# Mixed inputs for the first keys, no filler before the first projections, and another order of waits and loads

### What is the reference?

```python
xx = concatenate([zeros_like(x[:, :1]), x[:, :-1]], axis=1)      # the token before; x is layernormed
xk = x * time_mix_k + xx * (1.0 - time_mix_k)                    # xv, xr likewise
k = einsum('btc,dc->btd', xk, W_key)                             # v, r likewise
y = _wkv(w, time_first, k, v)                                    # scan over t, kept stable by a running maximum
x = x + einsum('btc,dc->btd', sigmoid(r) * y, W_output)

# second block, per step, on the layernormed x
r = decay * r + c * c;  inp = (x * r) @ Wi.T + bi                # c is the context
gate = sigmoid(inp @ Wg.T + bg)
state = tanh((gate * state + (1 - gate) * inp) @ A.T + inp @ Bm.T)
out = state @ Wo.T + bo
# third block: down(silu(gate(x)) * up(x)), weights rounded to ternary, activations to 8 bits
```

### What was edited?

The leading nine fillers and the filler after the first transposes go. The first chunk's keys are made from mixed tokens (`xkT`, four VectorE operations by halves) with the plain `wk`, in bank `ps_x`; the scaled key weights are still made, later in the lists, for the chunks after. The evacuation of the first transposed tokens is cut into two halves and stands first on ScalarE. `wk` is loaded from ScalarE's queue, and the second chunk's tokens are queued ahead of `wr`. The first chunk's `weigh` moves from GpSimd to VectorE, and ScalarE evacuates the values after the exponentials. In `step`, ScalarE waits for `pe_rec` first and then, in the steps that have such a wait, for `s_ring`; before it was the other way round.

```diff
@@ -215,6 +215,7 @@
                           for n, w in (("st", 6), ("mv", 2), ("ve", 1), ("rs", 1)))
 
         xnT = sb("xnT", [P, H, B + T * B])
+        xk_now, xkT = (sb(n, [P, H, FIRST.n]) for n in ("xk_now", "xkT"))
         yT, ret, inp, tau, ginp = (pair(sb, n, [P, H, TOKMAX]) for n in ("yT", "ret", "inp", "tau", "ginp"))
 
 
@@ -252,6 +253,7 @@
         s_st, s_mv, s_ve, s_rs, s_xn = ([sem(f"{n}{k}") for k in range(3)]
                                         for n in ("s_st", "s_mv", "s_ve", "s_rs", "s_xn"))
 
+        s_xk_now, s_xkT, s_xnT_half = sems("s_xk_now", "s_xkT", "s_xnT_half")
         pe_xnT, s_xnT, s_unmix = sems("pe_xnT", "s_xnT", "s_unmix")
         s_w_now, s_w_before = ([sem(f"{n}_{i}") for i in "kvr"] for n in ("s_w_now", "s_w_before"))
         pe_kvr = sems("pe_k", "pe_v", "pe_r")
@@ -300,7 +302,7 @@
 
         def kvr_bank(s, i):
 
-            return (ps_a, ps_f, ps_gu[0])[i] if s.c == 0 else ps_a
+            return (ps_x, ps_f, ps_gu[0])[i] if s.c == 0 else ps_a
 
         def triples(first, n):
 
@@ -336,6 +338,10 @@
             eng.tensor_tensor(hb(num[s.set][:]), hb(fp[s.set][:]), hb(vseg[s.set][:, :, :, 1:s.seg]),
                                ALU.add).then_inc(s_num, 1)
 
+        def weighted(eng, s):
+            eng.tensor_tensor(hb(bvseg[s.set][:, :, :, 1:s.seg]), hb(bseg[s.set][:, :, :, 1:s.seg]),
+                              hb(vseg[s.set][:, :, :, 1:s.seg]), ALU.mult).then_inc(s_bv, 1)
+
         def quotient(eng, s):
             wait(eng, s_numg, s.c + 1)
             wait(eng, s_rec, recs(s.c + 1))
@@ -378,10 +384,9 @@
 
             load_x(CHUNKS[0])
             sp.dma_start(cols[:], cols_d).then_inc(ld_small, 16)
-            weight("wk", wk, wk_d)
             weight("wv", wv, wv_d)
+            load_x(CHUNKS[1])
             weight("wr", wr, wr_d)
-            load_x(CHUNKS[1])
             sp.dma_start(cin[:], ctx_d).then_inc(ld_ctx, 16)
             weight("wo", wo, wo_d)
             weight("a", a32, a_d)
@@ -484,8 +489,7 @@
             def weigh(s):
                 wait(pool, s_exp, 3 * s.c + 2)
                 wait(pool, s_kvr[1], s.c + 1)
-                pool.tensor_tensor(hb(bvseg[s.set][:, :, :, 1:s.seg]), hb(bseg[s.set][:, :, :, 1:s.seg]),
-                                   hb(vseg[s.set][:, :, :, 1:s.seg]), ALU.mult).then_inc(s_bv, 1)
+                weighted(pool, s)
 
             def gate_y(s):
 
@@ -507,7 +511,7 @@
 
             run(None, start=[
                 (rstd, FIRST, 0), (mix_weights_r, True), (mix_weights_r, False), (rstd, SECOND, 0),
-                (weigh, FIRST), (numerator, pool, FIRST), (gate_y, FIRST),
+                (numerator, pool, FIRST), (gate_y, FIRST),
                 (carry, FIRST, oseg, kseg, s_o, carried_o), (carry, FIRST, qseg, bseg, s_q, carried_q),
                 (carry, FIRST, pseg, bvseg, s_p, carried_p), (rstd, FIRST, 1),
                 (carry, FIRST, rseg, cseg, s_retr, carried_r),
@@ -527,15 +531,16 @@
 
         @block.scalar
         def _(act):
+            act.dma_start(wk[:], wk_d).then_inc(ld_w["wk"], 16)
             act.wait_ge(ld_small, 16)
             act.activation(wdec[:], cols[:, 0, :], ACT.Exp).then_inc(s_exp_w, 1)
             act.wait_ge(s_ident16, 1)
 
             def step(s, g):
                 k = g - s.first
+                wait(act, pe_rec, g + 1)
                 if g == 0 or g in RING_STEPS:
                     act.wait_ge(s_ring, ring_done(g))
-                wait(act, pe_rec, g + 1)
                 if g == T - 1:
                     state = states[s.p][:, :, k * B:(k + 1) * B]
                 else:
@@ -562,6 +567,10 @@
 
             def evac_norm(s):
                 wait(act, pe_xnT, s.c + 1)
+                if s is FIRST:
+                    act.activation(xnT[:, 0, B:B + s.end * B], halves(ps_a, s)[:, 0], ACT.Copy).then_inc(s_xnT_half, 1)
+                    act.activation(xnT[:, 1, B:B + s.end * B], halves(ps_a, s)[:, 1], ACT.Copy).then_inc(s_xnT, 1)
+                    return
                 act.activation(xnT[:, :, B + s.first * B:B + s.end * B], halves(ps_a, s), ACT.Copy)\
                     .then_inc(s_xnT, 1)
 
@@ -678,8 +687,8 @@
                                ACT.Identity, bias=nmagic16[:, 0:1]).then_inc(s_hqT[q], 1)
 
             run(step, start=[
-                (mix_weights_now, 0), (evac_norm, FIRST), (mix_weights_now, 1), (evac_k, FIRST),
-                (exp_decay, FIRST), (evac_v, FIRST), (exp_key, FIRST), (exp_bonus, FIRST), (denominator, FIRST),
+                (evac_norm, FIRST), (mix_weights_now, 1), (mix_weights_now, 0), (evac_k, FIRST),
+                (exp_decay, FIRST), (exp_key, FIRST), (exp_bonus, FIRST), (evac_v, FIRST), (denominator, FIRST),
                 (evac_norm, SECOND), (evac_r, FIRST), (one_more, FIRST), (square_ctx, FIRST),
             ] + [(weight_sum, *mj) for mj in SUM_START] + [
                 (evac_k, SECOND), (evac_inp, FIRST), (evac_gate, FIRST),
@@ -850,6 +859,22 @@
                 dve.wait_ge(ld_small, 16)
                 dve.tensor_scalar(unmix[:], cols[:, 2:5, :], -1.0, 1.0, ALU.mult, ALU.add).then_inc(s_unmix, 1)
 
+            def mix_keys(s):
+
+                dve.wait_ge(s_unmix, 1)
+                for h in range(H):
+                    dve.wait_ge((s_xnT_half, s_xnT)[h], 1)
+                    dve.tensor_scalar(xk_now[:, h], xnT[:, h, B:B + s.n], cols[:, 2, h:h + 1], None, ALU.mult)\
+                        .then_inc(s_xk_now, 1)
+                    dve.wait_ge(s_xk_now, h + 1)
+                    dve.scalar_tensor_tensor(out=xkT[:, h], in0=xnT[:, h, 0:s.n], scalar=unmix[:, 0, h:h + 1],
+                                             in1=xk_now[:, h], op0=ALU.mult, op1=ALU.add).then_inc(s_xkT, 1)
+
+            def weigh(s):
+                wait(dve, s_exp, 3 * s.c + 2)
+                wait(dve, s_kvr[1], s.c + 1)
+                weighted(dve, s)
+
             def mix_weights_before(i):
 
                 dve.wait_ge(s_unmix, 1)
@@ -1021,10 +1046,12 @@
                     .then_inc(s_hqT[q], 1)
 
             run(step, start=[
-                (stats1, FIRST), (unmixed,), (norm1, dve, FIRST), (mix_weights_before, 0), (constants,),
-                (mix_weights_before, 1), (retention_decay,), (stats1, SECOND), (scan_max, FIRST),
+                (stats1, FIRST), (unmixed,), (norm1, dve, FIRST), (constants,),
+                (mix_keys, FIRST), (mix_weights_before, 1), (mix_weights_before, 0),
+                (retention_decay,), (stats1, SECOND), (scan_max, FIRST),
                 (difference, dve, FIRST, 0), (difference, dve, FIRST, 1), (difference, dve, FIRST, 2),
-                (norm1, dve, SECOND), (scan_q, FIRST), (bonus_q, FIRST), (scan_p, FIRST), (bonus_p, FIRST),
+                (norm1, dve, SECOND), (scan_q, FIRST), (bonus_q, FIRST), (weigh, FIRST), (scan_p, FIRST),
+                (bonus_p, FIRST),
                 (reciprocal, FIRST, 0), (quotient, dve, FIRST), (retention, FIRST), (residual1, FIRST),
                 (stats2, FIRST), (norm2, dve, FIRST), (retained, FIRST), (recurrence_weights, 0),
                 (recurrence_weights, 1), (recurrence_weights, 2), (recurrence_weights, 3), (gated_inp, dve, FIRST),
@@ -1060,6 +1087,8 @@
 
         @block.tensor
         def _(pe):
+            pe.wait_ge(s_warm, 1)
+
             def keep_warm(n, spare=ps_rec[1], add=False):
 
                 for a in range(0, n, WARM_N):
@@ -1067,8 +1096,6 @@
                     pe.matmul(spare[:, 0:w], warm[:, 0:P], warm[:, 0:w], start=not add, stop=True,
                               skip_group_check=add)
 
-            pe.wait_ge(s_warm, 1)
-            keep_warm(9 * WARM_N)
             pe.wait_ge(s_ident16, 1)
 
             def step(s, g):
@@ -1115,13 +1142,24 @@
 
             def norm1_T(s):
                 wait(pe, s_xn[0], s.c + 1)
-                wait(pe, *((s_kvr[0], 1) if s is SECOND else (s_kvr[2], s.c)))
+                wait(pe, *((s_xnT, 1) if s is SECOND else (s_kvr[2], s.c)))
                 transposes(ps_a, xn1[s.p], s).then_inc(pe_xnT, 1)
 
+            def mixed_keys(s, k):
+
+                if k == 0:
+                    pe.wait_ge(ld_w["wk"], 16)
+                wait(pe, s_xkT, k + 1)
+                for m in range(H):
+                    last = pe.matmul(halves(kvr_bank(s, 0), s)[:, m], wk[:, k, m * P:(m + 1) * P], xkT[:, k],
+                                     start=(k == 0 and m == 0), stop=(k == H - 1), skip_group_check=True)
+                if k == H - 1:
+                    last.then_inc(pe_kvr[0], 1)
+
             def kvr(s, i, m, before):
 
                 if m == 0 and not before:
-                    if s.c == 0:
+                    if s.c == (i == 0):
                         pe.wait_ge(s_w_now[i], 1)
                         pe.wait_ge(s_w_before[i], 1)
 
@@ -1287,8 +1325,8 @@
                 if missing > 0:
                     once.append((g, keep_warm, missing, spare_bank(g),
```

(4 more changed lines are left out.)

### What does the profiler show before the change?

One profiled execution on the slowest core, in us unless ns is written; L12 is line 12 of the kernel. 1 busy time (PEld: TensorE's weight loads), 2 busy tenths in 40 slices (PEclk: granted clock), 3 DMA queues, 4 the chain that ended last, 5 costly groups with the idle time before them and its releaser, 6 DMA issues.

```text
span 180.1 us, 5769 instructions; the slowest of 8 cores (171.5 to 180.1 us)
## 1 busy us (share of the span) xinstructions
PE 170.9 (95%) x2288; PEld 133.6 (74%) x2288; DVE 125.5 (70%) x525; ACT 82.1 (46%) x293; POOL 54.1 (30%) x131
## 2 busy tenths in 40 slices
PE   7798789999999999989999999999999999999993
PEld 2496376986798988868998998769976667575541
DVE  4689365788776688999857698894665376745462
ACT  3444722765566777634245644223262333173421
POOL 4285102334136474762242662200222000002100
PEclk9998888888888888888888888888888888888899
DMA  5799940000000000000000000000000000000000
GB/s 95 255 319 329 329 166 0 5 0 5 0 4 2 4 4 2 4 0 4 0 5 0 4 0 5 32 0 4 2 4 2 4 29 4 0 4 31 4 0 29
DMA packets 3339, 7.59 MB, mean 42 GB/s; under 512 B 496, under 2 KB 1648, under 8 KB 2928
## 3 DMA queue, kind: packets, MB, share of 16 engines
q1 hardware_dynamic: 3312, 7.22, 12.8%
HBM read 6.69 MB, written 0.52 MB: 40 GB/s over the span
## 4 chain that ended last, share of the span: by engine, by line
PE 83%; DVE 7%; ACT 3%; DMA 2%; issue 1%; POOL 1%; SPq 0%; DVEq 0%; ACTq 0%
PE ps_rec L1067 27%; PE ps_rec L1090 14%; PE ps_a L1132 12%; PE ps_rec L1095 7%; PE ps_x L1108 5%; PE ps_rec L1182 4%; PE ps_gu L1224 4%; PE ps_f L1114 2%; PE ps_x L1246 2%; DMA wk<-in_wk 2%; PE ps_x L1114 2%; PE ps_gu L1233 1%; DVE st L837 1%; DVE rseg L784 1%; PE ps_x L1101 1%
## 5 line engine op out<-in xcount | busy, mean ns | idle before, releaser
L1067 PE MATMUL ps_rec<-warm 128*128 128x376 f16 (+1 forms) x256 | 80.8, 398 | 1.2 <-DVE warm L703 1.2
L543 ACT ACTIVATE ps_ring<-ps_rec 128x8 f32<-128x8 f32 x127 | 20.6, 163 | 68.1 <-PE ps_rec L1095 64.2
L1090 PEld LDWEIGHTS ps_rec<-gs_hi,a_hi 128*128 128x128 f16 x508 | 37.4, 97 | 14.6 <-DVE gs_hi L720 12.8
L1090 PE MATMUL ps_rec<-gs_hi,a_hi 128*128 128x4 f16 x508 | 43.0, 170 | 0.8 <-DVE gs_hi L720 0.8
L720 DVE SCALAR_TENSOR_TENSOR gs_hi<-tau,ps_ring 128x8 f16<-128x8 f32 x127 | 21.2, 167 | 29.7 <-ACT ps_ring L543 28.1
L1090 PE MATMUL ps_rec<-gs_hi,a_lo 128*128 128x4 f16 x508 | 41.3, 167 | 0.0
L1090 PEld LDWEIGHTS ps_rec<-gs_hi,a_lo 128*128 128x128 f16 x508 | 34.0, 100 | 1.4
L1067 PEld LDWEIGHTS ps_rec<-warm 128*128 128x128 f16 x256 | 23.4, 102 | 13.6 <-issue 11.1
L1095 PE MATMUL ps_rec<-gs_lo,a_hi 128*128 128x4 f16 x508 | 31.2, 167 | 0.0
L724 DVE TENSOR_TENSOR_SCAN gs_lo<-ps_ring,gs_hi 128x24 f16<-128x24 f32 x127 | 26.2, 206 | 4.3
L1095 PEld LDWEIGHTS ps_rec<-gs_lo,a_hi 128*128 128x128 f16 x508 | 22.0, 96 | 0.0
(11 more groups left out here) (174 smaller groups left out, 280.8 us busy)
## 6 DMA issues: line engine op xcount, KB each, us to landing
w_in<-in_gate SPq DMA_DIRECT2D x1, 1024.0 KB, 10.1
w_in<-in_up SPq DMA_DIRECT2D x1, 1024.0 KB, 12.4
w_in<-in_down SPq DMA_DIRECT2D x1, 1024.0 KB, 15.7
xin<-in_x SPq DMA_DIRECT2D x4, 128.0 KB, 10.4
cin<-in_ctx SPq DMA_DIRECT2D x1, 512.0 KB, 6.5
out<-ot SPq DMA_DIRECT2D x4, 128.0 KB, 1.7
wk<-in_wk SPq DMA_DIRECT2D x1, 256.0 KB, 4.1
wv<-in_wv SPq DMA_DIRECT2D x1, 256.0 KB, 4.3
```

What stands on the lines that cost most here:

```text
L543: act.activation(state, halves(ps_rec[s.p], s)[:, :, k * B:(k + 1) * B], ACT.Tanh, scale=1.0 / PRE_SCALE).then_inc(s_state, 1)
L1067: pe.matmul(spare[:, 0:w], warm[:, 0:P], warm[:, 0:w], start=not add, stop=True, skip_group_check=add)
L1090: pe.matmul(out(m), w[:, k2, m * P:(m + 1) * P], gs_hi[q][:, :, k2, 2], start=False, stop=False, skip_group_check=True)
```

### How fast was the old version?

| | |
|---|---|
| time, median of 3 runs | 182.78 us (181.85 to 183.08) |
| the profiled execution's own time | 181.87 us |
| its span, slowest core (core 5) | 180.1 us, mean granted clock 0.83 |
| cores 0 and 1 | 173.4 us at 1.000; 173.3 us at 0.990 |
| core 6, the shortest | 171.5 us at 1.000 |
| TensorE busy on core 5 | 170.9 us (95%) |
| chain of waits, by engine | TensorE 83%, VectorE 7%, ScalarE 3%, DMA 2% |
| step 0 of the recurrence (first tanh) on core 5 | 29.0 us |

### What was expected?

The prediction named no overall bound; it placed the change in the prologue, where first keys wait for weights. Its terms summed to minus 0 to 0.8 us, giving 182.4 us, range 179.5 to 183.8; faster 0.27, same 0.60, slower 0.13.

### What happened to the run time?

| | before | after |
|---|---|---|
| time, median of 4 runs | 182.43 us (181.85 to 183.08) | 174.42 us (174.07 to 175.08) |
| the profiled execution's own time | 181.87 us | 174.25 us |
| span, slowest core | 180.1 us (core 5) | 172.5 us (core 3) |
| spans of cores 4 and 5 | 179.4, 180.1 us | 172.4, 171.8 us |
| mean span of the other six cores | 172.75 us | 171.75 us |

What follows compares the result with a forecast made beforehand.

Steps and rivals of the forecast that it cites:

- The granted clock no longer falls on core 5 after the lighter start: Whole run, the other-side case: core 5's clock no longer falls to 0.81, about 175 us, over 1% faster; faster overall 0.27.
- The lower clock at the start costs nothing: Prologue without filler: TensorE begins at the lower clock; core 1 at 0.72 from 5 to 10 us spanned no longer.
- Tanh's order matters little: Recurrence steps: the order of tanh's waits matters little, as TensorE idles 0.8 us in all for the step's operands.
- The prologue gives 0 to 0.8 us: Prologue, before the 128 steps: the sum of the forecast's terms, minus 0 to 0.8 us.
- the keys come 1.5 us earlier: First keys in the prologue: no wait for wk's scaling, four matmuls in place of eight, some 1.5 us earlier.
- the scan of the maximum near 9.7 us: VectorE in the prologue: 1.0 us of mixing fills 0.93 us of idle time; scan starts near 9.7 instead of 9.64.
- that of q near 12.3: Prologue, after GpSimd's scaling of wr and second chunk's rstd: scan of q starts at 12.30 us again, within half a microsecond.

### Why was the prediction wrong?

The forecast was 182.4 us (179.5 to 183.8), with no change the likeliest; measured were 174.42 against 182.43 us. The main cause is that TensorE's granted clock no longer falls to 0.81 on pairs of cores some 12 us after the start. The fall costs such a core 7 to 8 us (179.4 and 180.1 us on the two that fell, 172.75 us on average on the other six), and the time is that of the slowest core. With nothing but the ten early fillers taken out of the old kernel no core fell in 10 executions, and the time was 176.61 us; the old kernel beside it fell in 9 of 13 and had a median of 182.49 us. That is 5.9 of the 8.0 us.

- *"The granted clock no longer falls on core 5 after the lighter start", about 175 us.* This was named as the way in which the time ends on the other side, with its time right, but held unlikely. The failing step is the base of the sum: 182 us, with the fall in it, was taken for the kernel's own time. In the cores view of the old kernel two cores stood at 0.83 and about 180 us and six at 0.99 to 1.00 and 171.5 to 173.4 us, on the same program and the same amount of data. Such a difference is not the program's work; the first question should have been what the change does to it.
- *The lower clock at the start costs nothing, since core 1, which had it, was no longer than core 0.* Core 0 had it too, though its clock row reads 1.00: on both, the first projections took 0.85 us for four matmuls. Of the old kernel's six cores that did not fall, the two that began at the full clock (0.45 us for four) spanned 172.1 and 171.5 us, the four that began at the lower 172.9 to 173.4 us, on average 1.4 us more. The larger thing was not seen: in that profile the two cores that fell were among the four that began at the full clock. With the changed kernel's TensorE kept busy by twenty fillers up to the first keys, so that in the profiled execution all eight cores began at the full clock, 4 of 5 executions fell again and the median was 182.57 us. With the old ten fillers put back, the new prologue's waits let the clock drop on seven of the eight all the same, and none of 4 executions fell (174.08 us). So the ten fillers alone do not do it; what goes with the fall, as far as the profiles show how a kernel began, is a start of the real projections at the full clock on several cores, which the fillers brought about in the old prologue.
- *Tanh's order matters little, since TensorE idles only 0.8 us in all for the step's operands.* Wrong by 1.5 us in the recurrence: with the old order of waits put back the changed kernel took 175.69 us against 174.42, and the stretch from first to last tanh on core 0 126.5 us against 125.0. TensorE does not idle there because filler stands in the wait. What sets a step is the loop from tanh over two VectorE operations and the matmuls back to tanh, 0.96 us, and 0.06 us more in most of the 34 steps that wait for the ring, when that wait stands first.
- *The prologue gives 0 to 0.8 us; the keys come 1.5 us earlier, the scan of the maximum near 9.7 us, that of q near 12.3.* The scans came at 11.5 and 13.8 us on that core, and the first tanh 0.7 us later on average over the cores. Two terms were missing. The first tokens came about 1 us later; `wk` now loads beside them from a second queue, but no run changed that alone. And the keys, half as many matmuls, took 2.04 us at the lower clock, as long as the full set at the full one. Against an old prologue that starts at the lower clock too, the new parts do a little better: 175.69 us (old order of waits) against 176.61 us (old kernel without early filler), 0.9 us by the medians, but only 0.3 us by the first tanh in the two profiles (29.2 and 29.6 us on average over the cores).

By steps the 8 us are thus about 5.9 for the early filler, 0.3 to 0.9 for the other new parts of the prologue and 1.3 for the order of waits (182.49, 176.61, 175.69, 174.42 us; the last was not measured beside the others, and the executions of the second scatter by 2.3 us). The 5.9 is what the fall costs less what the lower clock at the start costs: without the filler the first tanh comes at 29.6 us on average in place of 28.7. Where no core falls, the change is worth some 2 to 3 us: 174.42 us against a median of 176.7 us in the old kernel's six executions without a fall. The changed kernel with the ten fillers back has a ratio of 0.9809 to four of these, with an interval of 0.9682 to 0.9937, that is 1 to 6 us.

Three things stay open. Why one pair falls and another, begun at the same clock, does not: in the profiled executions of two kernels all eight cores began at the full clock, and in one no pair fell, in the other two did. Whether the additional filler itself has a part in it, beside the clock that it keeps up: in the changed kernel twenty fillers were tried with a full-clock start and ten with a lower one, not twenty with a lower one. And why the order of two waits is worth 0.06 us. The Trainium skill, page "Perfetto Trace Analysis", section "Identifying Dependency Chains", says that an instruction which waits on several engines may have separate instructions with the additional waits put before it; the trace shows tanh's start but not those instructions.

### What carries over to other kernels?

When some cores of one program show a lower granted clock and a longer span than the rest, the slowest core's time is not the kernel's own: look at what TensorE does just before the fall, and ask of every change whether it softens that start. Filler ahead of a prologue that waits for loads did not shorten the slowest core's time here (176.61 us without it, 176.1 to 178.3 us with it when no core fell), and cost 5.9 us when the fall came with it. A TensorE that is busy with filler hides a loop limited by latency: take the step's length from the loop's parts, not from the busy share or from idle time.

### What was not expected of the hardware?

- How the first 12 us ran went with what came after: the four kernels whose profile shows the first projections at the lower clock (on all cores, or on all but one) ran 22 executions and never fell, with TensorE as busy later on as in the old kernel (29.6 of the 30 us from 30 to 60 us), and core 5 of the old kernel, once fallen, stood at 0.81 from 12 to 170 us.
- The granted clock in the windows view read 1.00 on core 5 of the changed kernel from 5 to 15 us, while its matmuls up to 12.7 us took nearly twice their later time (1.06 us against 0.61 us for four). At the start of these traces the matmuls' own durations tell the clock; the row does not.
- The order of two waits ahead of one instruction was worth 0.06 us in most of the steps that have both.
